# Vision tokenizer: the second half of each x tile loaded in two pieces, and placed at other points of the DMA queue

### What is the reference?

```python
b, c, hh, ww = features.shape            # 64 images, C=64, H=W=64; stride 4, 8 heads
x = features.reshape(b, c, h, s, w, s)
reduce_feats = x.mean((3, 5)).reshape(b, c, hw).transpose(0, 2, 1)
unf = x.transpose(0, 1, 2, 4, 3, 5).reshape(b, c, hw, n).transpose(0, 2, 3, 1)
q = _ln(reduce_feats, ln_q_w, ln_q_b) @ Wq.T
kv = _ln(unf, ln_kv_w, ln_kv_b) @ Wkv.T
...
attn = jax.nn.softmax(jnp.einsum('bhpd,bhpnd->bhpn', q * scale, k), axis=-1)
aggre = jnp.einsum('bhpn,bhpnd->bhpd', attn, v)
return reduce_feats + aggre @ proj_w.T + proj_b
```

### What was edited?

The second half of a slot becomes two pieces of 1024 pixels (512 KB), each with a semaphore of its own. In the steady state the first of them is issued when chunk 6 of the values is done, ahead of the shares' write; then come the write and two broadcasts; the second piece is issued when chunk 8 is done; and six broadcasts follow it instead of two. GpSimd waits for one piece ahead of each of its two operations on the second half; TensorE and ScalarE wait for both.

```diff
+    PARTS_OF_X = ((0, HALF), (HALF, HALF + HALF // 2), (HALF + HALF // 2, PIX))
...
-    x_in = [[sem(f"x_in{s}{h}") for h in "ab"] for s in range(NX)]
+    x_in = [[sem(f"x_in{s}{h}") for h in "abc"] for s in range(NX)]
...
-        def load(s, h, pair):
-            at = s * PIX + h * HALF
-            sp.dma_start(xt[:, at:at + HALF], x[pair][:, h * HALF:(h + 1) * HALF]).then_inc(x_in[s][h], 16)
+        def load(s, p, pair):
+            lo, hi = PARTS_OF_X[p]
+            sp.dma_start(xt[:, s * PIX + lo:s * PIX + hi], x[pair][:, lo:hi]).then_inc(x_in[s][p], 16)
...
         for s in range(NX):
-            for h in range(2):
-                load(s, h, s)
+            for p in range(3):
+                load(s, p, s)
 
         def step(n, i, s):
             more = there(n) and (not isinstance(n, int) or n + NX < NP)
             if more:
                 sp.wait_ge(S["vx"], n * NCH + 4)
                 load(s, 0, i * NX + (NX + s))
+                sp.wait_ge(S["vx"], n * NCH + 6)
+                load(s, 1, i * NX + (NX + s))
             if there(n + 1):
                 put_shares(n + 1, (s + 1) % NX)
-                for c in range(NCH - 2):
+                for c in range(2):
                     spread_shares(n + 1, (s + 1) % NX, c)
             if more:
                 sp.wait_ge(S["vx"], n * NCH + NCH)
-                load(s, 1, i * NX + (NX + s))
+                load(s, 2, i * NX + (NX + s))
             if there(n + 1):
-                for c in range(NCH - 2, NCH):
+                for c in range(2, NCH):
                     spread_shares(n + 1, (s + 1) % NX, c)
...
+            if h == 1:
+                pool.wait_ge(x_in[s][1 + part], loads)
+            elif part == 0:
+                pool.wait_ge(x_in[s][0], loads)
             if part == 0:
-                pool.wait_ge(x_in[s][h], loads)
                 pool.wait_ge(S["pooled"], 2 * a + h)
...
-            pe.wait_ge(x_in[s][h], loads)
+            for p in ((0,), (1, 2))[h]:
+                pe.wait_ge(x_in[s][p], loads)
...
-            act.wait_ge(x_in[s][h], loads)
+            for p in ((0,), (1, 2))[h]:
+                act.wait_ge(x_in[s][p], loads)
```

### Where does the old version spend its time?

How to read it: one execution, slowest core, us unless ns; L and a number is a source line. 1 busy time by engine, 2 the same in 40 slices (tenths; PEclk the granted TensorE clock), 3 DMA queues, 4 the chain that set the end, 5 groups by cost and what they waited for, 6 DMA issues and landing times. The chain is left out here.

```text
span 2442.5 us, 40382 instructions
## 1 busy us (share of the span) xinstructions
PE 2041.4 (84%) x12862; PEld 979.0 (40%) x12862; DVE 1699.9 (70%) x3753; ACT 1389.7 (57%) x2587; POOL 627.7 (26%) x759
## 2 busy tenths in 40 slices
PE   7887878878787888887777687778779999999997
PEld 2333333333334566555444455555423232323222
DVE  2886767667687565555999656756667777777785
ACT  4554545445453677776777566566535555555553
POOL 6877668677773000000000011001000000000000
PEclk9998999889898899998999889899689999999999
DMA  5767566657664000000000100000000000000000
GB/s 201 207 206 200 172 187 196 181 169 216 178 182 108 1 1 0 0 0 0 1 0 0 26 1 0 0 0 0 0 1 5 7 6 9 4 9 4 9 5 14
DMA packets 72647, 152.97 MB, mean 63 GB/s; under 512 B 25168, under 2 KB 27216, under 8 KB 64080
## 3 DMA queue, kind: packets, MB, share of 16 engines
q1 hardware_dynamic: 72528, 151.30, 21.0%
HBM read 138.69 MB, written 12.58 MB: 62 GB/s over the span
## 5 line engine op out<-in xcount | busy, mean ns | idle before, releaser
L1920 DVE SCALAR_TENSOR_TENSOR mo_hid<-psum,mo_nb,mo_gbs 128x1024 f32<-128x1024 f32 x256 | 328.1, 1282 | 138.2 <-ACT mo_gbs L1789 97.1
L1789 ACT ACTIVATE mo_gbs<-psum 128x1024 f32<-128x1024 f32 x256 | 261.0, 1020 | 226.6 <-PE psum L1692 226.6
L256 PE MATMUL psum<-tok_x,tok_wkc 64*64 64x256 f32 x2048 | 292.0, 405 | 80.9 <-DVE tok_zp L696 64.5
L256 PE MATMUL psum<-tok_x,tok_wvc 64*64 64x256 f32 x2048 | 291.6, 406 | 3.5 <-DVE tok_zp L696 3.3
L1707 PE MATMUL psum<-mo_hid,mo_w2c 128*64 128x512 f32 x1024 | 276.6, 619 | 7.4 <-DVE mo_hid L1920 5.3
L1701 PE MATMUL psum<-mo_hs,mo_stage 64*128 64x512 f32 x1024 | 264.1, 594 | 0.3 <-DVE mo_dsel L1975 0.3
L1441 POOL TENSOR_TENSOR ho_mr<-ho_vps,ho_tab 128x256 f32<-128x256 f32 x32 | 23.2, 726 | 925.2 <-ACT ho_vps L1390 925.1
L681 DVE TENSOR_TENSOR tok_kq<-psum,tok_qs 128x512 f32<-128x512 f32 x256 | 174.6, 682 | 118.9 <-PE psum L256 118.8
L256 PEld LDWEIGHTS psum<-tok_x,tok_wkc 64*64 64x64 f32 x2048 | 134.2, 139 | 306.4 <-issue 267.5
L375 POOL TENSOR_TENSOR tok_zh<-tok_zp 128x256 f32<-128x256 f32 x256 | 189.9, 742 | 31.4 <-DVE tok_zp L696 31.3
L346 POOL TENSOR_TENSOR tok_half<-tok_x 128x512 f32<-128x512 f32 x128 | 163.3, 1278 | 126.3 <-DMA tok_x<-x 126.1
(11 more groups left out here) (299 smaller groups left out, 4265.5 us busy)
## 6 DMA issues: line engine op xcount, KB each, us to landing
tok_x<-x SPq DMA_DIRECT2D x64, 1024.0 KB, 7.6
tok_wide<-tok_shared SPq DMA_DIRECT2D x256, 256.0 KB, 5.2
tok_shared<-tok_share SPq DMA_DIRECT2D x32, 256.0 KB, 2.0
out<-mo_yb SPq DMA_DIRECT2D x64, 64.0 KB, 1.6
weights_sb<-weights_in SPq DMA_DIRECT2D x1, 1789.0 KB, 8.8
consts_sb<-consts SPq DMA_DIRECT2D x1, 1042.0 KB, 4.9
mo_stage<-experts_up SPq DMA_DIRECT2D x2, 512.0 KB, 6.4
mo_wdown<-experts_down SPq DMA_DIRECT2D x1, 512.0 KB, 9.0
```

Source lines behind the costliest of these rows:

```text
L256: return nc.tensor.matmul(out, lhsT, rhs, start=start, stop=stop, **kw)
L1789: A(images(gbs[e % 2]), ps[:, GB:GB + 2, :], ACT.Copy).then_inc(S["gbs"], 1)
L1920: V.scalar_tensor_tensor(images(hid[e % 2]), ps[:, at:at + 2, :], nb1[:, e:e + 1], images(gbs[e % 2]), ALU.max, ALU.mult)\
```

### What were the times without the change?

| | |
|---|---|
| time, median of 3 (lowest to highest) | 2443.34 us (2437.45 to 2444.79) |
| profiled execution: time, span | 2444.24 us, 2442.5 us |
| mean granted TensorE clock | 0.928 |
| busy over the span | PE 84%, DVE 70%, ACT 57%, POOL 26% |
| tok_x<-x, 64 issues | 1024.0 KB each, 7.6 us to landing |
| tok_wide<-tok_shared, 256 issues | 256.0 KB each, 5.2 us to landing |
| tok_shared<-tok_share, 32 issues | 256.0 KB each, 2.0 us to landing |

### What happened to the run time?

Change in run time: -2.6%.

The kernel after took 2378.33 us (median of 6 runs, 2374.83 to 2392.25), the kernel before 2444.07 us (6 runs, 2437.45 to 2450.49). The ratio is 0.9739, with a 95% interval of 0.9717 to 0.9761: 66 us, or 2.6%, faster. The profiled execution took 2376.47 us, and its span was 2374.7 us.

A forecast was written before the change was run, and what follows sets the result against it. TensorE, the busiest engine, was taken to be held up through GpSimd's wait for x: from 2443 us, 39 us saved (1.4 us a step, 28 steps), less 1 us for tight broadcasts, gave 2405 us, range 2383 to 2440.

The forecast's parts named there:

- GpSimd's wait sets the step: In each tokenizer step GpSimd stands 4.2 us for the second half of x; the change was expected to remove this.
- How the wait reaches TensorE: In tokenizer steps, late GpSimd sums hold VectorE 1.9 us; TensorE waits 2.2 us for VectorE's product, 0.8 us for pooled pixels.
- The size: In the tokenizer TensorE gains 1.4 us a step of its waits, 39 us over 28 steps with a load.
- The price of the new order: In the tokenizer the broadcasts still land in time by a narrow margin, so 1 us in all is taken off.
- The strongest counter-case: Tokenizer queue slower than assumed: VectorE waits 2 us a step for a broadcast, giving 2479 us; slower had chance 0.15.

### Why was the prediction right on the direction and wrong on the size?

**The main cause.** In each step of the tokenizer GpSimd, which works in order, stood about 4 us for the second half of x, because that transfer was issued behind six broadcasts of 256 KB; everything that GpSimd does next came late, and TensorE, the busiest engine, waited. With every transfer where it was and GpSimd reading the first half, which had long landed, in place of the second, so that only its wait went away, the kernel took 2362.48 us instead of 2446.16. The change takes away about three quarters of the wait (94.9 to 24.4 us in the same 24 steps) and took 2378.33 us instead of 2444.07. About 34 of the 58 us that these steps gained are idle time of TensorE, and about 24 are shorter busy time, most of it from a granted clock of 0.95 instead of 0.92. The shares' write, 256 KB, landed 2.0 us after its issue (median) in the kernel before and 4.2 us in the kernel after, where a piece of x is issued just ahead of it. The Trainium skill, "DMA: Bandwidth & Descriptors", section "Queues, rings and completion order", says that each DMA engine consumes the descriptors of one issuing engine's ring in their order; the traces agree, with these 2.0 and 4.2 us, and with GpSimd's wait, which fell from 94.9 to 29.0 us in 24 steps when four of the six broadcasts were moved behind the second half.

**GpSimd's wait sets the step: right.** The prediction read it from the waits (4.2 us a step). Issuing the undivided second half behind two broadcasts instead of six gave 2382.57 us against 2442.81 by itself, almost all of the gain. The two pieces in the old order gave 2410.7 us, and with the first of them issued early but the second still behind six broadcasts 2418.23 us.

**How the wait reaches TensorE: right as far as it went.** The prediction named VectorE's wait for the late sums (1.9 us a step) and TensorE's waits for VectorE and for the pooled pixels (3.0 us a step). In 24 steps TensorE's wait for VectorE's products fell from 52.2 to 37.2 us, and its wait for the pooled pixels, 19.3 us, went away. The late sum of chunk 0 does not carry the loss alone: with GpSimd adding up chunk 0 before it turned to x, VectorE's wait ahead of the reduction fell from 46.8 to 25.9 us in 24 steps and the kernel still took 2439.22 us against 2442.81. That other late work of GpSimd, such as the pooled pixels and the softmax weights, makes up the rest is argued and not shown one by one.

**The size: wrong, and this is the step that failed.** The prediction counted 1.4 us a step as TensorE's idle time saved, 39 us in 28 steps, and forecast 2405 us with a range from 2383, above the 2378.33 us measured. In the same 24 steps TensorE's idle time fell from 104.4 to 70.6 us: 1.41 us a step, the term as it was predicted. The prediction worked its 1.4 out of no rows and only placed it below two others (3.0 and 1.9 us a step), so that it fits to the digit is partly luck. The step that failed is that TensorE's busy time was silently taken as fixed: it fell as well, from 465.4 to 441.1 us for the same 4608 matmuls, 1.0 us a step that the sum left out. Together that is 2.42 us a step, and 28 x 2.42 = 68 us.

Most of this is the clock. Read from slices of the trace, the granted clock was 0.50 for 96 us of the 24 steps before and for 55 us after, and TensorE was busy for 76 and 37 us of these. At 0.50 the matmuls of keys and values start 0.43 us apart (424.67 to 426.01 us of the kernel before) where they start 0.22 us apart at 1.00 (420.24 to 420.90), so at the full clock about half of the 76 and 37 us would do: an estimate of 38 and 18 us lost to the low clock, a difference of 20 of the 24 us. The other 4 us stay open.

How the clock falls is seen in one stretch of the kernel before, read as slices of 2 us (start and end, length, busy times of PE, PEld, DVE, ACT, POOL, then the granted clock, DMA share, GB/s):

```profile
416.00:418.00 2.00, 1.09 (x20) 0.67 (x24) 1.97 (x6) 1.97 (x4) 2.00 (x3) 1.00 0.08 33
418.00:420.00 2.00, 1.00 (x9) 0.09 (x8) 2.00 (x4) 1.97 (x4) 2.00 (x3) 1.00 0.00 0
420.00:422.00 2.00, 1.09 (x16) 0.60 (x16) 2.00 (x6) 1.02 (x2) 1.92 (x4) 1.00 0.38 139
422.00:424.00 2.00, 1.59 (x10) 0.48 (x10) 1.55 (x3) 0.45 (x2) 2.00 (x4) 0.73 0.36 125
424.00:426.00 2.00, 2.00 (x16) 0.80 (x16) 0.00 (x0) 0.99 (x2) 2.00 (x3) 0.50 0.99 259
```

TensorE was busy 3.18 of the 6 us from 416 to 422, broken up by three waits of 1.26, 1.23 and 1.08 us, of which the timeline shows the last two, with what followed:

```profile
420.24 0.43 PE L256 MATMUL psum<-tok_x,tok_wkc 64*64 64x256 f32 x2 [1.23 <-DVE tok_zp L696]
...
422.41 0.49 PE L256 MATMUL psum<-tok_pooled,consts_sb 128*128 128x128 f32 x2 [1.08 <-POOL tok_pooled L367]
422.83 1.91 PE L256 MATMUL psum<-tok_x,consts_sb 128*32 128x512 f32 x8
```

Then the granted clock fell from 1.00 (2.4 GHz) to 0.50 (1.2 GHz), and the group of matmuls for the means took 1.91 us, where it had taken 1.07 at 417.94. These waits do not bring the fall each time: one step earlier the same two, 1.23 and 1.08 us, stand ahead of 398.62 and 400.80, and the clock stayed at 1.00 in all slices from 382 to 404. In the kernel after the corresponding stretch shows TensorE busy 5.69 of 6 us and the clock at 1.00 all the way:

```profile
406.00:412.00 6.00, 5.69 (x56) 2.53 (x56) 5.97 (x13) 4.54 (x7) 5.92 (x9) 1.00 0.68 218
412.00:416.00 4.00, 4.00 (x52) 1.85 (x52) 2.80 (x6) 2.10 (x6) 4.00 (x5) 1.00 0.35 121
```

The kernel after is not free of low stretches: the clock fell near 392.5 us too, behind a wait of 3.81 us (ahead of 391.65) for which the profile names no releaser, and the waits of that kind are as long as before (32.7 us in the 24 steps, 32.5 before).

That these gaps hold the clock down, and that the clock costs time, is shown by a run: eight matmuls in each step that add zeros, put into two of these gaps of the kernel before, raised the granted clock from 0.92 to 0.96 and made the kernel 18 us faster (2427.95 beside 2446.16 us), with GpSimd's wait still at 83.9 us. The Trainium skill, "TensorE: Matmul & The Clock Gate", section "Part 1: The HAM clock gate (the "warmup" mystery)", says that the gate follows how busy the engine has been of late and knows the levels of 1.2 and 2.4 GHz; the traces agree, with 0.50 and 1.00 in these slices.

**The price of the new order: small, as predicted, but the waits for broadcasts were put too low.** The prediction took off 1 us in all, because broadcasts would land just in time. VectorE waited 19.5 us for them in the 24 steps, 0.8 us a step: the shares' write now queues behind a piece of x (in one step 4.6 us from its issue to that of the first broadcast, 2.1 before). With the undivided second half and no piece ahead of the write that wait was 0.6 us in all, and the time was the same within the intervals; GpSimd waited a little longer there (29.0 beside 24.4 us). So what VectorE's 19.5 us cost in time is not shown. The strongest counter-case, 2 us a step for a broadcast and 2479 us, did not come.

**What stays open.** The kernel in which GpSimd moved its first sum ahead had less idle time of TensorE in its 24 steps than the kernel before (91.8 beside 104.4 us) and yet a lower granted clock (0.90 beside 0.92). The clocks of the whole executions agree: 0.920 to 0.927 in its ten runs, 0.927 to 0.933 in thirteen of the kernel before. So the clock does not follow the sum of idle time alone. Its longest wait for VectorE's product was 4.7 us, where it was 3.1; whether the length or the place of the gaps decides, no run here separates.

### What carries over to other kernels?

When a transfer that an in-order engine waits for shares a queue with others, ask of each one ahead of it whether its consumer comes later; here moving four broadcasts behind the second half of x was worth 60 us with no other edit. When waits of the busiest engine go away, look at its granted clock before summing: in 24 steps TensorE's matmuls got 24 us shorter where its idle time fell by 34. A wait that names one operation (here the sum of chunk 0) can be a symptom of its engine running late as a whole, and moving that operation alone then gains little (2439.22 beside 2442.81 us).

### What did the runs show of the hardware that was not expected?

Adding work made the kernel faster: eight more matmul calls a step, by estimate 44 us of work at the full clock over 24 steps, gave 18 us less in all; they went into time in which TensorE stood idle (104.4 us in 24 steps before, 55.4 with them), and the other matmuls took some 20 us less. And the granted clock fell without any long standstill: behind waits of 1.26, 1.23 and 1.08 us, with TensorE busy 3.18 us of the 6 before, it went to 0.50. One step earlier waits of 1.23 and 1.08 us left it at 1.00.
